# Scores or the turn between the state's sums and the chunk's own, with the products of q and v moved up

**Profiler page.** The page is one execution under the profiler, slowest core; times in us unless marked ns, Lnnn a source line. Parts: engine busy times, 40 slices in busy tenths (PEclk is TensorE's granted clock), DMA queues, the critical chain, the costliest instruction groups (busy, mean ns, idle before and its releaser), DMA issues.

```text
span 294.1 us, 13797 instructions
## 1 busy us (share of the span) xinstructions
PE 249.7 (85%) x5750; PEld 189.7 (64%) x5750; DVE 188.5 (64%) x841; ACT 168.3 (57%) x467; POOL 173.1 (59%) x326
## 2 busy tenths in 40 slices
PE   3777989999999999898999999999999998989500
PEld 1534667777767777676776777777777776767400
DVE  2546555678767765775686676767676756756540
ACT  3153636676576656656667666766676566566500
POOL 6033312546946854955866597569657648655785
PEclk9999999999999999999999999999999999999955
DMA  5800011011212302202312221122123023012112
GB/s 162 220 0 19 22 38 57 31 30 57 67 40 62 85 23 64 79 29 62 85 43 63 65 84 42 54 78 72 40 56 84 30 56 85 30 43 72 30 27 54
DMA packets 26306, 17.20 MB, mean 58 GB/s; under 512 B 3458, under 2 KB 25602, under 8 KB 26244
## 3 DMA queue, kind: packets, MB, share of 16 engines
q1 hardware_dynamic: 26244, 16.32, 19.9%
HBM read 6.47 MB, written 4.72 MB: 38 GB/s over the span
## 4 chain that ended last, share of the span: by engine, by line
PE 54%; SPq 14%; DMA 9%; DVE 7%; ACT 6%; issue 4%; POOL 4%; POOLq 0%; DVEq 0%
PE bankVS L345 10%; PE bankN L402 9%; SPq L272 7%; PE bankX L480 5%; DMA h<-in_txt 5%; PE bankX L484 5%; PE bankVS L452 4%; PE bankVS L472 3%; ACT A L583 3%; SPq L253 3%; DMA h<-himg 3%; PE bankVS L438 3%; PE bankX L506 3%; SPq L240 2%; DVE stat L687 2%
## 5 line engine op out<-in xcount | busy, mean ns | idle before, releaser
L833 POOL TENSOR_TENSOR rr<-ms,minus_half 128x3 f32<-128x3 f32 x24 | 21.1, 880 | 72.2 <-DVE ms L748 72.2
L345 PE MATMUL bankVS<-qbd,k 64*64 64x256 f32 x576 | 48.1, 401 | 9.0 <-ACT A L583 6.3
L687 DVE BATCH_NORM_STATS2 stat<-h 128x6 f32<-128x128 f32 x144 | 32.3, 279 | 34.6 <-DMA h<-in_txt 22.7
L402 PEld LDWEIGHTS bankN<-vp,A 64*64 64x64 f32 x2304 | 43.4, 134 | 14.1 <-issue 11.9
L402 PE MATMUL bankN<-vp,A 64*64 64x17 f32 x2304 | 46.7, 207 | 6.5
L583 ACT ACTIVATE A<-bankVS 128x512 f32<-128x512 f32 x72 | 43.0, 597 | 14.1 <-PE bankVS L350 10.9
L836 POOL TENSOR_TENSOR rn<-ve,minus_half 128x3 f32<-128x3 f32 x24 | 20.5, 852 | 29.9 <-DVE ve L695 29.9
L841 POOL TENSOR_SCALAR xn<-h,rn 128x128 f32<-128x128 f32 x72 | 33.2, 472 | 2.5
L857 POOL TENSOR_SCALAR y<-h,sc,rn 128x128 f32<-128x128 f32 x72 | 33.2, 474 | 2.4
L345 PEld LDWEIGHTS bankVS<-qbd,k 64*64 64x64 f32 x576 | 15.6, 131 | 19.6 <-ACT A L583 9.5
L846 POOL TENSOR_TENSOR h<-h,tt 128x384 f32<-128x384 f32 x24 | 24.1, 1005 | 6.4 <-DVE tt L775 6.4
(11 more groups left out here) (115 smaller groups left out, 544.4 us busy)
## 6 DMA issues: line engine op xcount, KB each, us to landing
result<-y SPq DMA_DIRECT2D x48, 96.0 KB, 2.4
qbd<-q SPq DMA_DIRECT2D x92, 48.0 KB, 1.9
h<-in_txt SPq DMA_DIRECT2D x32, 96.0 KB, 3.1
h<-in_txt SPq DMA_DIRECT2D x16, 64.0 KB, 2.6
pix<-in_patches SPq DMA_DIRECT2D x1, 512.0 KB, 6.5
h<-himg SPq DMA_DIRECT2D x7, 64.0 KB, 2.7
pix<-in_patches SPq DMA_DIRECT2D x1, 384.0 KB, 4.7
wts<-in_weights SPq DMA_DIRECT2D x1, 324.0 KB, 4.7
```

What stands on the lines that cost most here:

```text
L345: pe.matmul(sc_ps[C * half:C * half + C, hh, :], k[r][ch, x0:x0 + C], qbd[r][ch, :, x0:x0 + C], start=True, stop=False, skip_group_check=True)
L402: mm = pe.matmul(nd_ps[rows_of(half, hh), half, c0:c0 + W1E], A[j][tok, hh, h4, :], vp[r][tok, j, HB * hh + h4, :], start=False, stop=(h4 ...
L687: ins = dve.bn_stats(stat[:, j, :], src[:, j, :])
```

**Old kernel.**

| | before |
|---|---|
| time, median of 3 runs | 296.37 us (294.49 to 298.35) |
| profiled execution | 295.97 us, span 294.1 us |
| granted TensorE clock, mean | 0.977 of full speed |
| PE busy (matmul) | 249.7 us, 85% |
| PEld busy (weight load) | 189.7 us, 64% |
| DVE busy | 188.5 us, 64% |
| POOL busy | 173.1 us, 59% |
| ACT busy | 168.3 us, 57% |
| chain that ended last | PE 54%, queue of SP 14%, DMA 9%, DVE 7%, ACT 6% |

**Reference program.**

```python
h = concatenate([tok(x), txt], axis=1)             # 16 x 576 x 128
n = layernorm(h)
q, k, v = split(n @ qkv_w.T + qkv_b)               # 8 heads of 16
q, k = (elu(q) + 1) / sqrt(E), elu(k) + 1
cum = clip(cumsum(log(0.9 + 0.1 * sigmoid(n @ decay_w.T + decay_b))), -50, 50)
kd, qd = k * exp(-cum), q * exp(cum)
num = qd . cumsum(kd v^T);  den = qd . cumsum(kd) + 1e-6
o = (num / den) @ out_w.T + out_b
h = h + o * rsqrt(mean(o * o) + 1e-8) * norm_scale
h = h + layernorm(h)                               # the last stage hands its input on
```

**Patch.** TensorE's order in a step changes, and the orders of ScalarE and VectorE follow it. The products of q and v come right behind the first tile's state sums. The second tile's scores come behind them, and the third tile's scores stand between the second tile's `inter` and `intra`. The turn of the group before and the decay sums stand between the third tile's `inter` and `intra`. The decay sums move from the bank of v to a bank of scores, so the semaphores between them change: the product of v waits for the copy of v and not for the clipped decay sums, the decay sums wait for the last Relu, and the first scores of a group wait for the clipping. SP issues the loads of text ahead of the copies of q into blocks (`qbd`).

```diff
-        cum_ps = bankV[:, TILES * VD:TILES * VD + TILES * H]
+        cum_ps = bankS[:, 1, HB * C:HB * C + TILES * H]
...
             for c in STEPS:                        # SP
                 n = c + 1
+                if 0 <= c and c + 3 < N_GROUPS:
+                    if c >= GROUPS:
+                        sp.wait_ge(s_h2, c - 2)
+                    load_text(c + 3)
+                    if c % GROUPS == 0:
+                        load_image(c + 3)
                 if 0 <= n < N_GROUPS:
                     sp.wait_ge(s_q, n + 1)
...
                 if 0 <= c - 4 < N_GROUPS:
                     store(c - 4)
-                if 0 <= c and c + 3 < N_GROUPS:
-                    if c >= GROUPS:
-                        sp.wait_ge(s_h2, c - 2)
-                    load_text(c + 3)
-                    if c % GROUPS == 0:
-                        load_image(c + 3)
...
             def scores(g, j):
+                if j == 0:
+                    pe.wait_ge(s_clip, g + 1)
...
             def project(g):
                 pe.wait_ge(s_oT, g + 1)
-                if g + 2 < N_GROUPS:
-                    pe.wait_ge(s_clip, g + 3)
...
             def make_v(g):
                 if g > 0:
-                    pe.wait_ge(s_clip, g)
+                    pe.wait_ge(s_vc, g)
...
             def cumulate(g):
                 pe.wait_ge(s_before, 3 * g + 3)
-                if g < 2:
-                    pe.wait_ge(s_vc, g + 1)
+                if g == 0:
+                    pe.wait_ge(s_u, 3)
                 else:
-                    pe.wait_ge(s_oT, g - 1)
+                    pe.wait_ge(s_A, TILES * g)
...
                     inter(c, 0)                    # TensorE
-                    scores(c, 1)
-                    intra(c, 0)
                 if new:
                     make_q(n)
                     make_v(n)
...
                 if cur:
-                    scores(c, 2)
+                    scores(c, 1)
+                    intra(c, 0)
                     add_state(c, 1)
                     inter(c, 1)
+                    scores(c, 2)
                     intra(c, 1)
                 if new:
                     make_k(n)
-                if old:
-                    turn(m)
                 if cur:
                     add_state(c, 2)
                     inter(c, 2)
-                    intra(c, 2)
+                if old:
+                    turn(m)
                 if new:
                     cumulate(n)
...
+                if cur:
+                    intra(c, 2)
                 if new:
                     turn_k(n)
...
-                if cur:                            # ScalarE
-                    relu_scores(c, 1)
                 if new:
                     act.activation(eq[r]...)       # exponentials of q and of the decay
                     act.activation(ez[r]...)
+                if cur:
+                    relu_scores(c, 1)
+                if new:
                     act.activation(vs[r]...)       # copy of v
+                    act.wait_ge(s_lam, 2 * n + 2)
+                    act.activation(L[r]...)        # logarithm
                 if cur:
                     relu_scores(c, 2)
                 if new:
-                    act.wait_ge(s_lam, 2 * n + 2)
-                    act.activation(L[r]...)
                     act.wait_ge(s_kps, n + 1)
...
-                if cur:                            # VectorE
-                    copy_state(c, 1)
                 if scaled:
                     dve.wait_ge(s_rr, e + 1)       # tt: scaled output
...
+                if cur:
+                    copy_state(c, 1)
...                                                # before: sums of the decay
+                if cur:
+                    copy_state(c, 2)
+                if new:
                     dve.wait_ge(s_ke, n + 1)       # k
...
-                if cur:
-                    copy_state(c, 2)
```

More of the change, by code:

```diff
@@ L542, in _ @@
                 if c == 0:
-                    pe.wait_ge(s_clip, 2)
+                    pe.wait_ge(s_vc, 2)
                     image_h(2)
@@ L600, in _ @@
                     act.activation(ez[r][:, :, :], v_ps[:, :, D:VD], ACT.Exp, scale=-1.0).then_inc(s_ez, 1)
+                if cur:
+                    relu_scores(c, 1)
+                if new:
                     act.activation(vs[r][:, :, :], v_ps[:, :, 0:D], ACT.Copy).then_inc(s_vc, 1)
+                    act.wait_ge(s_lam, 2 * n + 2)
+                    act.activation(L[r][:, :, :], er[r][:, :, :], ACT.Ln, scale=0.1, bias=base[:, 0:1]).then_inc(s_L, 1)
                 if cur:
@@ L604, in _ @@
                 if new:
-                    act.wait_ge(s_lam, 2 * n + 2)
-                    act.activation(L[r][:, :, :], er[r][:, :, :], ACT.Ln, scale=0.1, bias=base[:, 0:1]).then_inc(s_L, 1)
                     act.wait_ge(s_kps, n + 1)
@@ L788, in _ @@
                                           ALU.add).then_inc(s_before, 1)
-                    dve.wait_ge(s_ke, n + 1)
-                    dve.scalar_tensor_tensor(k[r][:, :], ek[r][:, :], 1.0, xqk_ps, ALU.min, ALU.max).then_inc(s_k, 1)
                 if cur:
@@ L793, in _ @@
                 if new:
+                    dve.wait_ge(s_ke, n + 1)
+                    dve.scalar_tensor_tensor(k[r][:, :], ek[r][:, :], 1.0, xqk_ps, ALU.min, ALU.max).then_inc(s_k, 1)
                     dve.wait_ge(s_cum, n + 1)
```

**Outcome.** The kernel now needs 8.6% less time.

| | before | after |
|---|---|---|
| time, median | 295.43 us (293.70 to 298.35) | 269.46 us (268.26 to 270.84) |
| ratio, 95% interval | | 0.914 (0.906 to 0.922) |
| profiled span | 294.1 us | 269.0 us |
| PE busy | 249.7 us, 85% | 238.2 us, 89% |
| DVE, POOL, ACT busy | 188.5, 173.1, 168.3 us | 187.2, 172.1, 165.2 us |

The time before is now the median of four runs. Medians are over all runs and ratios over the fast ones alone; leaving out the slow ones, those over 1.5% above the kernel's fastest, moves no median in this document by more than 1 us.

The account below looks back on a forecast made before the run. TensorE was taken to set the pace, in 24 steps of 10.04 us; its idle 0.68 us per step made 16 us (280 us if all went), three quarters of it, 12 us, gave 284 us, range 279 to 292 in 8 of 10 cases.

Parts of the forecast that it names:

- Where TensorE waits: TensorE's idle time: 8.6 us ahead of the scores, 5.8 of it for ScalarE's Relu, and 5.4 us ahead of own sums.
- If all of it went, the time would be 280 us: TensorE's idle 14.0 us over 20.7 steps, 0.68 us per step, 16 us over 24 steps, all removed.
- the 0.14 us of issue: TensorE's wait for the state's sums to be written before the chunk's own sums, to be filled with other work.
- I count on three quarters: Of TensorE's 16 us of idle time 12 us would go, giving 284 us, as some waits remain or come up.
- the 16 us: TensorE's idle time ahead of scores and own sums: 0.68 us per step over 24 steps.
- Waits for Relus behind the exponentials and the logarithm: On ScalarE, later Relus make TensorE wait 0.61 us twice per step: at the strongest 29 us more, 309 us.
- Early text: Text loaded ahead of q blocks removes VectorE's 1.80 us stall; q comes sooner, which should end TensorE's 2.8 us too.
- the 2.8 us ahead of the first scores: Part of TensorE's 8.6 us idle ahead of scores, with no releaser shown; earlier text and q should end it.

**Why the direction was right and the time wrong.**

The prediction was 284 us, 279 to 292; measured were 269.46 us. Faster was right; the likeliest time was 14.5 us too high, and the low end of the range 9.5 us.

**The main cause of the gain is that TensorE no longer waits for results that hang on its own last work.** Its step of 10.04 to 10.18 us, where nothing else held it, became 8.98 to 9.26 us. That is 0.98 us times 24 steps, 23.5 of the 26.0 us; between two kernels that both load text early the new order was worth 22.3 us (291.74 to 269.46 us). Text loaded ahead of the q blocks is what lets it run at that pace: with the transfers alone put back in their old order the changed kernel took 283.93 us.

**Where TensorE waits: right.** The prediction named the Relu ahead of the second tile's scores, and the state's sums ahead of the chunk's own. Idle time at these two kinds of matmul fell from 14.0 us in 210 us to 2.1 us in 195 us. With the second tile's scores put back ahead of q and v, the wait for the Relu was there again with 5.6 us in 20 steps, and the kernel took 286.55 us.

**"If all of it went, the time would be 280 us": this step failed.** It took TensorE's idle column, 14.0 us over 20.7 steps or 0.68 us per step, as all that could be had. In it the wait for the state's sums to be written was priced at the 0.14 us of issue. From start to start it costs 0.31 us: the own sums began 0.43 us behind the state's sums, and what now stands there begins 0.12 to 0.14 us behind them in most steps. With the turn and the decay sums alone taken out of that place the kernel took 278.03 us, 8.6 us more, 0.36 us per step. The reason lies in the records: eight small matmuls start within 0.12 us, but the last of them still counts as busy for 0.2 us, so most of the wait is booked as work. The row of weight loads showed more of it: 0.25 us without a load ahead of the own sums. The Trainium skill, page "Perfetto Trace Analysis", section "Tensor Engine Instruction (MATMUL, LD_WEIGHTS)", says that the profiler estimates a matmul's end from a model and does not observe the array finishing; the trace agrees, with 0.13 us of idle beside 0.31 us between starts. The Trainium skill, page "TensorE: Matmul & The Clock Gate", section "Step-by-step: what each phase is for", says that the end of one matmul overlaps the beginning of the next when they are issued back to back; the trace fits that, with records of 219 ns that start 0.12 us / 8 = 15 ns apart, though the kernel puts these eight into four different quarters of the array, and how much of the overlap comes from that is not shown.

The sum with the measured terms: two such waits per step at 0.36 us, 17.3 us (the one that the third tile's scores fill was not taken out alone; put into the kernel before, with the other fill and early text, these scores shortened the stretch from the product of q to that of k from 3.27 to 2.90 us); the Relu, 6.3 us over the whole trace of before; early text, 4.9 us, as moved alone in the kernel before. Together 28.5 us: 267 us, against 269.46 measured. That it comes so near is in part luck, for the terms do not simply add: early text, the fill at the third tile and the early q and v, each taken out of the changed kernel alone, cost 14.5, 8.6 and 17.1 us, 40.2 us together, more than the 26.0 us gained.

**"I count on three quarters", 12 of the 16 us: wrong too.** Waits for Relus behind the exponentials and the logarithm were expected to take a part back. They did not: TensorE waited 0.2 us for a Relu in 195 us.

**Early text: right in kind, too small in weight.** It was counted as the 2.8 us ahead of the first scores. Before, q blocks, store, text, its landing, statistics and q formed a loop; in the changed kernel with late text it went round in 9.81 us. That hardly shows while TensorE needs 10.1 us, and it binds once TensorE needs 9.1 us. So one and the same move gave 4.9 us in the kernel before (291.74 us) and 14.5 us in the changed one. The prediction treated it as an addend.

**The parts depend on each other.** Scores and the turn in the gaps alone brought the kernel before to 290.54 us, with early text to 285.45 us. There the decay sums waited for the copy of the turn, which lies in the same PSUM cells, and 0.42 of 0.62 us per step were lost again. The bank change, which the prediction did not price, takes that wait away; it was not tried alone, nor was the new place of VectorE's state copies. And q and v early are worth more than the Relu: with them late the kernel took 17.1 us more, and TensorE also waited 6.1 us in 20 steps for VectorE's running sums of the decay. Here too the idle time is too small a price: the waits for the Relu and for these sums are 11.7 us in 20 steps, 14 us in 24, but the decay sums started 0.78 to 0.93 us behind the turn instead of 0.35 us, and with them the stretch from the product of k to its turn grew by 0.57 us per step, 13.7 us in 24. Together with the Relu's 6.7 us that more than covers the loss.

**What to carry to other kernels.**

Price a wait inside TensorE's own stream from start to start, against the same pair with other work between, since its idle column showed only 0.13 of the 0.31 us of such a wait here. When the pacing engine gets faster, look for the loop through other engines and the transfer queue that is next in length, and break it in the same change. Work that fills a gap must not share PSUM cells with what follows it.

**What was not expected of the hardware.**

- A matmul that waits for a semaphore of the last of eight small matmuls before it starts 0.43 us behind the first of them instead of 0.12 us, though the profile shows 0.13 us of idle time.
- By the starts of the records matmuls do not always start in the order in which the program has them: in the changed kernel two of the third tile's own sums start at 129.44 and 129.46 us, and two of the decay sums' matmuls, which stand ahead of them, at 129.50 us. The same is seen in step after step. Why was not looked into.
- A transfer issued behind others on SP's queue is late by their issue times: four q blocks took 2.44 us and a store 1.37 us before text could be issued.
- In the changed kernel two steps of those from 50 to 245 us took 10.5 and 10.6 us, with 0.94 and 1.00 us of idle time in the midst of the third tile's own sums, where the program has no wait and the profile shows no releaser. The kernel before with early text had three such stalls, of 1.10, 0.29 and 0.49 us. What they waited for stays open.
- In the changed kernel the second tile's Relu ends at 126.69 us and the third tile's scores start at 126.75 us, so that place has no slack left; whether the Relu already holds it was not tried.
